# An attention and FFN layer on eight cores: part of the PSUM evictions moved from VectorE to ScalarE

## What was changed

In three places that evict TensorE's results from PSUM, part of the evictions goes to ScalarE. Of the transposes of stage A, batch b = 1 of each row tile; of the `v` projection, the right half (the pair of banks was one VectorE copy of 1024 columns, and is now two copies of 512, one on each engine); of the transposes of stage B, batches 1, 3, 5 and 7. What reads the results waits for both engines. The order of emission stays.

```diff
--- before.py
+++ after.py
@@ -450,9 +450,14 @@
                 dst = xfg[:, :].rearrange("p (c t) -> p c t", t=512)[
                     :, 4 * b:4 * b + 4, t * 128:(t + 1) * 128]
                 srcb = bank.ap.rearrange("p (c t) -> p c t", c=4)
-                ev = read_bank("vector", [bank],
-                               lambda e, d=dst, s=srcb: e.tensor_copy(d, s),
-                               inc="vS")
+                if b == 0:
+                    ev = read_bank("vector", [bank],
+                                   lambda e, d=dst, s=srcb: e.tensor_copy(d, s),
+                                   inc="vS")
+                else:
+                    ev = read_bank("scalar", [bank],
+                                   lambda e, d=dst, s=srcb: e.copy(d, s),
+                                   inc="sS")
                 ev_evacT[(i, b)] = ev
 
     def proj_group(g, kind):
@@ -506,11 +511,15 @@
                 mmsR.append(((lambda b=bkR: b.ap), lhs,
                              (lambda hc=hc: wvb[:, hc * H + 512: hc * H + 1024])))
             mm_group_pair(bkL, bkR, mmsL, mmsR, waits=xfg_ready + [ev_wv])
-            dst = vt[:, tile * H:(tile + 1) * H]
-            ev = read_bank("vector", [bkL, bkR],
-                           lambda e, d=dst, s=full: e.tensor_copy(d, s),
-                           inc="vS")
-            ev_vevac[tile] = ev
+            dstL = vt[:, tile * H: tile * H + 512]
+            dstR = vt[:, tile * H + 512:(tile + 1) * H]
+            evL = read_bank("vector", [bkL],
+                            lambda e, d=dstL, s=bkL.ap: e.tensor_copy(d, s),
+                            inc="vS")
+            evR = read_bank("scalar", [bkR],
+                            lambda e, d=dstR, s=bkR.ap: e.copy(d, s),
+                            inc="sS")
+            ev_vevac[tile] = (evL, evR)
 
     def emit_proj(g):
         if g < NQG:
@@ -628,7 +637,7 @@
             return e.dma_start(dstw, srcw)
         ev_w1.append(E.op("gpsimd", fn, waits=[kf_free[ks]], inc="dGp"))
 
-    ev_kready = {g: ev_vevac[g * 4 + 3] for g in range(NKG)}
+    ev_kready = {g: list(ev_vevac[g * 4 + 3]) for g in range(NKG)}
 
     def emit_qdma(qt):
         g, k = qt // 4, qt % 4
@@ -686,7 +695,7 @@
                     (lambda hc=hc, qa=qa: qa[:, hc * 128:(hc + 1) * 128]),
                     (lambda hc=hc, ks=ks: kf[:, hc * TKV + ks * 512: hc * TKV + (ks + 1) * 512]),
                 ))
-            ev_stop = mm_group(bank, mms, waits=ev_qdma[qt] + [ev_kready[ks]])
+            ev_stop = mm_group(bank, mms, waits=ev_qdma[qt] + ev_kready[ks])
             if qt == NQT - 1:
                 kf_free[ks] = ev_stop
             if ks == 7:
@@ -767,9 +776,14 @@
             if b == 7:
                 ev_transp_last[qt] = ev_tr
             dst = ptb[:, b * 512:(b + 1) * 512]
-            ev = read_bank("vector", [bank],
-                           lambda e, d=dst, s=bank.ap: e.tensor_copy(d, s),
-                           waits=fence_pt, inc="vS")
+            if b % 2 == 0:
+                ev = read_bank("vector", [bank],
+                               lambda e, d=dst, s=bank.ap: e.tensor_copy(d, s),
+                               waits=fence_pt, inc="vS")
+            else:
+                ev = read_bank("scalar", [bank],
+                               lambda e, d=dst, s=bank.ap: e.copy(d, s),
+                               waits=fence_pt, inc="sS")
             fence_pt = []
             ev_transpPT[(qt, b)] = ev
 
@@ -782,7 +796,8 @@
                          (lambda kb=kb: vt[:, kb * H: kb * H + 512])))
             mmsR.append(((lambda: BK[6].ap), lhs,
                          (lambda kb=kb: vt[:, kb * H + 512: kb * H + 1024])))
-        wctx = [ev_transpPT[(qt, b)] for b in range(8)] + [ev_vevac[NKT - 1]]
+        wctx = ([ev_transpPT[(qt, b)] for b in range(8)]
+                + list(ev_vevac[NKT - 1]))
         ev_ctx_stop = mm_group_pair(BK[5], BK[6], mmsL, mmsR, waits=wctx)
         if qt == NQT - 1:
             vt_free[0] = ev_ctx_stop
```

## What the kernel has to compute

```python
x = x + layernorm(attn(layernorm(x), W_qkv, W_out))
x = x + layernorm(ffn(layernorm(x), router_w, w1, b1, w2, b2))
# attn: y = einsum('bsh,oh->bso', x, W_qkv).reshape(*x.shape, 3); q, k, v = y[..., 0], y[..., 1], y[..., 2]
#       softmax(q @ k.T / sqrt(1024)) @ v @ W_out.T      (one head of width 1024)
# ffn:  (gelu(x @ w1 + b1) @ w2 + b2) * sum(top-2 router weights, normalised to 1);  F = 4096
```

## Where the time went without the edit

| what | value |
|---|---|
| device time, two runs | 1769.78 and 1988.2 us, median 1878.99 us |
| the profiled execution: its own time | 1776.08 us |
| the profiled execution: span of the slowest core | 1774.5 us |
| PE (TensorE matmul) busy | 1440.4 us, 81% |
| DVE (VectorE) busy | 485.7 us, 27% |
| ACT (ScalarE) busy | 612.0 us, 34% |
| mean granted TensorE clock, slowest core | 0.909 |
| PE waiting for the evictions of `ptb` (DVE) | 50.7 us, 65 waits |
| PE waiting for the evictions of `vt` (DVE) | 35.5 us, 24 waits |
| chain that ended last, share by engine | PE 74%, DVE 11%, issue 6%, DMA 5%, ACT 3% |

### Its profile

How to read it: one execution, slowest core, us unless ns; L and a number is a source line. 1 busy time by engine, 2 the same in 40 slices (tenths; PEclk the granted TensorE clock), 3 DMA queues, 4 the chain that set the end, 5 groups by cost and what they waited for, 6 DMA issues and landing times.

```text
span 1774.5 us, 19477 instructions; the slowest of 8 cores (1761.2 to 1774.5 us)
## 1 busy us (share of the span) xinstructions
PE 1440.4 (81%) x6816; PEld 649.5 (37%) x6816; DVE 485.7 (27%) x1006; ACT 612.0 (34%) x1261; POOL 170.8 (10%) x149
## 2 busy tenths in 40 slices
PE   0578888888688888888888888856997898798896
PEld 0233333333244333444444444322343343343342
DVE  0243434333233333333333333323101201201100
ACT  0533114330112333333333333344454354354334
POOL 1000000000000000000000000220022013012003
PEclk9999998999889888888888888877998899999998
DMA  9322201200500111111111111959403003002002
GB/s 140 63 37 48 46 23 31 32 14 0 89 7 1 30 30 31 30 30 30 30 30 31 30 31 30 149 125 175 74 30 90 0 25 95 1 24 72 1 1 83
DMA packets 51616, 81.54 MB, mean 46 GB/s; under 512 B 19648, under 2 KB 27840, under 8 KB 51520
## 3 DMA queue, kind: packets, MB, share of 16 engines
q0 software_dynamic: 27280, 50.35, 16.4%
q1 hardware_dynamic: 24240, 29.94, 5.7%
HBM read 97.08 MB, written 20.97 MB: 67 GB/s over the span
## 4 chain that ended last, share of the span: by engine, by line
PE 74%; DVE 11%; issue 6%; DMA 5%; ACT 3%; POOL 1%; DVEq 0%; ACTq 0%; POOLq 0%; SPq 0%
PE pAll L185 36%; PE pAll L160 35%; DVE ptb L771 2%; DMA xgb<-xo 2%; PE pAll L216 2%; DVE xfg L454 2%; DVE vt L511 2%; DMA qs<-qstage 2%; DVE m L698 1%; DMA x2lt<-x2s 1%; DVE qstage L482 1%; POOL eot L1218 1%; PE pAll L1082 1%; DVE x2f L1099 1%; DVE cfm L810 0%
## 5 line engine op out<-in xcount | busy, mean ns | idle before, releaser
L160 PE MATMUL pAll<-kf,qtile 128*128 128x512 bf16 x1024 | 263.4, 419 | 9.7 <-ACT diagb L751 5.1
L160 PE MATMUL pAll<-x2f,w1b 128*128 128x512 bf16 x1024 | 239.6, 398 | 24.9 <-ACT h1g L1183 20.1
L185 PE MATMUL pAll<-vt,ptb 128*128 128x512 bf16 x1024 | 225.1, 381 | 0.9 <-DVE ptb L771 0.9
L185 PE MATMUL pAll<-w2b,h1g 128*128 128x512 bf16 x1024 | 221.7, 379 | 4.1 <-ACT h1g L1183 4.1
L698 DVE TENSOR_REDUCE m<-pAll 128x1 f32<-128x512 f32 x128 | 88.6, 692 | 331.9 <-PE pAll L160 330.1
L709 ACT ACTIVATE pbuf<-pAll,nb 128x512 bf16<-128x512 f32 x128 | 87.4, 683 | 244.5 <-DVE nb L703 244.5
L160 PEld LDWEIGHTS pAll<-kf,qtile 128*128 128x128 bf16 x1024 | 108.6, 107 | 153.9 <-issue 56.9
L160 PEld LDWEIGHTS pAll<-x2f,w1b 128*128 128x128 bf16 x1024 | 103.4, 102 | 158.6 <-issue 50.1
L185 PEld LDWEIGHTS pAll<-w2b,h1g 128*128 128x128 bf16 x1024 | 99.9, 98 | 125.9 <-issue 6.0
L185 PEld LDWEIGHTS pAll<-vt,ptb 128*128 128x128 bf16 x1024 | 100.6, 98 | 122.8 <-issue 3.1
L185 PE MATMUL pAll<-wvb,xfg 128*128 128x512 bf16 x512 | 115.7, 379 | 35.5 <-DVE vt L511 35.5
(11 more groups left out here) (110 smaller groups left out, 1140.4 us busy)
## 6 DMA issues: line engine op xcount, KB each, us to landing
xrt<-xo POOLq DMA_DIRECT2D x16, 512.0 KB, 5.3
x2s<-x2t SPq DMA_DIRECT2D x16, 512.0 KB, 3.1
w1b<-w POOLq DMA_DIRECT2D x8, 1024.0 KB, 30.1
w2b<-w POOLq DMA_DIRECT2D x4, 2048.0 KB, 43.1
x2rt<-x2s SPq DMA_DIRECT2D x16, 512.0 KB, 5.4
y<-yt SPq DMA_DIRECT2D x16, 512.0 KB, 3.8
xgb<-xo POOLq DMA_DIRECT2D x16, 256.0 KB, 6.7
qs<-qstage POOLq DMA_DIRECT2D x16, 256.0 KB, 2.9
```

The lines of the kernel that those rows point to most:

```text
L160: return e.matmul(o(), l(), r(), start=st, stop=sp)
L185: return e.matmul(o(), l(), r(), start=st, stop=sp)
```

## Timing with the edit

Run time went up by 2.4%.

The kernel became slower: 1816.51 us in the median against 1774.41 us before, a ratio of 1.0241 with a 95% interval of 1.0223 to 1.0258.

A forecast was written before the change was run, and what follows sets the result against it. It took in-order ScalarE, late behind the layer norm, to make TensorE wait in stage B's transposes. Terms 60 - 4 - 19 + 12 = +49 us on 1776 gave 1825 us; it predicted 1823 us, between 1790 and 1850.

The forecast's parts named there:

- the term of +60 us for stage B: Stage B transposes: ScalarE copies wait for the layer norm, scores start 4.3 us later in 14 of 16 tiles: +60 us.
- The term of -4 us for the first two tiles: Stage B, first two tiles, no layer norm ahead: may win some 2 us each, -4 us.
- The two terms of stage A, -19 and +12 us: Stage A: halved `v` evictions and shorter transposes start, -19 us; queued statistics stall `k` 3 to 5 us in three groups, +12.
- The other side that the prediction named: Layer norm does not hold copies up; halved waits for `ptb` and `vt` give about 1733 us; faster by over 2%: 0.08.

## Afterwards

### Why the prediction was right in its cause and wrong in the size of one term

The main cause of the slowdown: the change hands copies of PSUM to ScalarE at a point of its stream where the layer norm of an earlier query tile stands ahead of them. ScalarE executes in order; in the tile read, the first of the copies begins 7.08 us after the first batch of transposes (820.81 and 813.73 us), and TensorE waits 4.31 us for its bank. Such a tile went from 44.36 to 47.73 us; 14 of the 16 tiles have a layer norm ahead. With only the first of the four copies on ScalarE the kernel took 1822.71 us (1.0254 of before, 1.0219 to 1.029); with only the last of them, when the layer norm is done, 1769.04 us (0.9962, 0.9946 to 0.9979). It was not the number of copies that counted, but when the engine is free for them.

- The forecast was 1823 us (its terms add up to 49 us, which makes 1825 us on 1776); it came to 1816.51 us, 42 us above 1774.41. Direction and cause were right, the sum was 7 us too high.
- The prediction said that ScalarE's copies would be held up by the layer norm, and TensorE by the copies. That was right, in place and in manner: the last operation of the layer norm ends at 820.90 us in a tile of the changed kernel, and the first copy starts at 820.81 us (neighbours on ScalarE overlap by some 0.1 us in the trace). With ScalarE's part of the layer norm put behind the transposes and all copies left on ScalarE, the eight batches took 6.66 us up to the next scores, in place of 10.98 us.
- The step that failed is the size of the term of +60 us for stage B. It took the later start of the scores (4.3 us, measured 4.05) for the loss of a tile, in 14 tiles, and put what follows in the tile at no change. But the scores behind the batches took 0.68 us less (a granted clock of 0.71 in place of 0.62), so that a tile lost 3.37 us and 14 tiles 47 us. With the first two tiles the prediction had +56 us for stage B; from the first context to the last it grew by 49.2 us on core 2, where the whole span grew by 43.2 us in place of 49. Why the granted clock was higher there stays open.
- The term of -4 us for the first two tiles was too large. Without a layer norm ahead, the scores of the first tile started 5.76 us after the first batch in place of 6.19 us, and those of the second 5.56 in place of 5.64 us (core 2): half a microsecond in all, where 4 were forecast. The batches go through two banks, and in a tile with a layer norm a bank's round of copy, handover and four transposes took about 1.4 us on ScalarE (820.81 to 822.19), while VectorE had gone through two copies in 1.3 us before.
- The two terms of stage A, -19 and +12 us, (the split of `v`, and ScalarE's statistics queued behind its copies of `xfg`) partly cancelled, as forecast: the first context started 6.1 us earlier on core 2, beside the 7 us that they add up to. The wait for `v` fell by 0.43 us each (1.48 to 1.05), not by 0.55. `k` took 3.7, 4.5 and 5.0 us more in the three groups without `q` (20.47 in place of 15.98 us in the second of them), as the 3 to 5 us forecast. The two terms came apart in two further kernels: with `v` alone split, the cores at a granted clock of 0.909 or more took 18 us less than those of the kernel before (medians of 1748.7 and 1766.6 us), and with `xfg` split as well 9 us less (1757.2 us).
- The other side that the prediction named, 1733 us if the layer norm did not hold up the copies, did not come with the change. With the layer norm behind the transposes and only stage B split, the two best runs took 1743.49 and 1752.45 us, though not for the reason given there: in the tile read, the batches were only 0.18 us shorter than before (6.75 in place of 6.93 us), and most of its gain, 40.94 in place of 44.36 us, came at a higher granted clock (0.96 in place of 0.88).

A reader of the Trainium skill could have expected the opposite: "TensorEngine Tiling (Array Packing)", PSUM Bottleneck, advises, where packed matmuls make the copy out of PSUM the bottleneck, to use both ScalarE and VectorE for evacuating it. Here that gained with the copies of `v` (waits of 1.05 in place of 1.48 us) and lost with those of stage B; the measurement decides, and in this kernel the advice held where the second engine was free in time. The Trainium skill, "TensorE: Matmul & The Clock Gate", Architectural detail: the array is 16× 32×32, not 1× 128×128, calls the queues of ScalarE and VectorE strict FIFO; the trace agrees: with the first copy alone on ScalarE, it started behind the layer norm, and its bank kept TensorE waiting for 4.30 us.

### What to carry to other kernels

Before work is given to an engine because it is idle on average (ScalarE was busy for 34% of the span here), look at what stands ahead of it in that engine's stream at that moment, and when that ends in the timeline: the engine's last operation ended at 811.03 us there, and the first copy would have been due near 804.5 us. Here the move cost nothing for the copy that comes last, or once the work ahead was emitted behind it. The copies in turn delay what comes behind them: in stage A the statistics of the next group ran behind ScalarE's copies of `xfg`, and `k` took 3.7 to 5.0 us more. Where the transposes took two banks in turn, TensorE went at the pace of the later engine: with half of the copies on ScalarE it waited 4.31 us for one bank, although VectorE was done with the other.

### What the runs showed that was not expected

The granted clock in stage B can settle in more than one pattern. With the layer norm behind the transposes, tiles of 41.0 us became the rule on most cores, where the kernel before has 44.4 us, though the batches and the waits of TensorE were almost the same. The output projection, behind the same wait of 2.00 us, took 5.30 us in most tiles of the kernel before (granted clock 0.67) and 3.61 us in such a tile (1.00); with only stage B split and the layer norm behind, both lengths came in neighbouring tiles of one core. The kernel before has both as well: on its core 5 the tile from 574.55 to 615.85 us took 41.30 us, with 6.92 us for the batches and 3.61 us for the output projection, and the next one 44.50 us, with the same 6.92 us and 5.30 us. In all, the two best runs of the kernel with only stage B split and the layer norm behind took 24 and 33 us less than the kernel before (1752.45 and 1743.49 against 1776.52 us). What sets the pattern was not settled; a shorter stretch of transposes is not enough to explain it, since 0.27 us of it were saved and 3.37 us of the tile.
